# Setup split at its loads, and the lower stream's state copied ahead of the last two groups' stores

## The edit

The setup's loads count on two semaphores: the first 14 (EARLY) on `setup_loaded`, the other 38 on `weights_loaded`. VectorE's setup waits for the first 14 alone; the centring of the network's weights, and the turn of `bd2`, become `network_dve` and `network_pe`, which run behind VectorE's setup and behind TensorE's three table parts. ScalarE and TensorE wait for `network_ready` ahead of the first pass. In the `gat` passes SyncE waits for `last` and issues the copy `mgb <- mg` ahead of the stores of groups 100 and 101 instead of behind them.

```diff
@@ pass_sp, behind the walk: for c in range(G - 5, G)
                 if kind in MLP_IN:
+                    if c == G - 2:
+                        move_state(sp, kind)
                     store(0, c)
@@
-        def merge_sp(sp, kind):
+        def move_state(sp, kind):
+
             sp.wait_ge(sem("last"), order(kind) + 1)
             sp.dma_start(mgb[:, :], mg[64:128, :]).then_inc(sem("moved"), 16)
+
+        def merge_sp(sp, kind):
+            if kind not in MLP_IN:
+                move_state(sp, kind)
             sp.wait_ge(sem("merged"), order(kind) + 1)
@@ load_inputs
-            def load(dst, src, name="setup_loaded"):
+            def load(dst, src):
                 n[0] += 16
-                act.dma_start(dst, src).then_inc(sem(name), 16)
+                act.dma_start(dst, src).then_inc(sem("setup_loaded" if n[0] <= 16 * EARLY else "weights_loaded"), 16)
@@
-        LOADS = 6 + 1 + 2 + 1 + 4 + 2 * (8 + 2 + 1) + 3 + 3 + 2 * (1 + 1 + 1 + 4 + 1)
+        EARLY = 6 + 1 + 2 + 1 + 4
+        LOADS = EARLY + 2 * (8 + 2 + 1) + 3 + 3 + 2 * (1 + 1 + 1 + 4 + 1)
@@ setup_pe
+        def network_pe(pe):
+
+            pe.wait_ge(sem("network_centred"), 1)
             pe.matmul(ps[7][:, 0:1], bd2row[:, :], cst[0:1, CI:CI + 1], start=True, stop=True) \
                 .then_inc(sem("bd2_turned"), 1)
+            pe.wait_ge(sem("network_ready"), 1)
@@ setup_dve
-            dve.wait_ge(sem("setup_loaded"), 16 * LOADS)
+            dve.wait_ge(sem("setup_loaded"), 16 * EARLY)
...
-            for t, p in ((wd1, 7), (wd2, 128), (bd2row, 1)):
-                (centring: reduce, scale, add)
-            c(dve.tensor_scalar(wc["pt"][0:64, 0:64], wc["pt"][0:64, 0:64], -1.0, None, ALU.mult))
             dve.sem_inc(sem("amat_made"), 1)
...
-            dve.wait_ge(sem("bd2_turned"), 1)
-            c(dve.tensor_copy(pv4[:, 2:3], ps[7][:, 0:1]))
@@
+        def network_dve(dve):
+
+            c = dve_chain(dve)
+            dve.wait_ge(sem("weights_loaded"), 16 * (LOADS - EARLY))
+            (the same centring of wd1, wd2, bd2row, and the sign of wc["pt"])
+            dve.sem_inc(sem("network_centred"), 1)
+            dve.wait_ge(sem("bd2_turned"), 1)
+            c(dve.tensor_copy(pv4[:, 2:3], ps[7][:, 0:1]))
+            dve.sem_inc(sem("network_ready"), 1)
@@ the engines' programs
 tensor:  setup_pe; tables_pe x 3; +network_pe; windows_pe; passes
 vector:  setup_dve; +network_dve; windows_dve; passes
 scalar:  setup_act; tables_act x 3; +wait network_ready; passes
```

More of the change, by code:

```diff
@@ L1446, in setup_dve @@
             dve.sem_inc(sem("places_ready"), 1)
+        def network_dve(dve):
+            c = dve_chain(dve)
+            dve.wait_ge(sem("weights_loaded"), 16 * (LOADS - EARLY))
+            for t, p in ((wd1, 7), (wd2, 128), (bd2row, 1)):
+                v = t[:, :].rearrange("p (c f) -> p c f", c=2)
+                c(dve.tensor_reduce(mcol[0:p, :], v, AX, ALU.add))
+                c(dve.tensor_scalar(mcol[0:p, :], mcol[0:p, :], -1.0 / D, None, ALU.mult))
+                c(dve.tensor_tensor(v, v, mcol[0:p, :].unsqueeze(2).to_broadcast([p, 2, 64]), ALU.add))
+            c(dve.tensor_scalar(wc["pt"][0:64, 0:64], wc["pt"][0:64, 0:64], -1.0, None, ALU.mult))
+            dve.sem_inc(sem("network_centred"), 1)
+            dve.wait_ge(sem("bd2_turned"), 1)
+            c(dve.tensor_copy(pv4[:, 2:3], ps[7][:, 0:1]))
+            dve.sem_inc(sem("network_ready"), 1)
         def setup_act(act):
@@ L1618, in _ @@
                 tables_pe(pe, KINDS[0], q)
+            network_pe(pe)
             windows_pe(pe)
@@ L1632, in _ @@
             setup_dve(dve)
+            network_dve(dve)
             windows_dve(dve)
@@ L1647, in _ @@
                 tables_act(act, KINDS[0], q)
+            act.wait_ge(sem("network_ready"), 1)
             for kind in KINDS:
```

## The program it belongs to

```python
def _gat_conv(x, src, dst, num_nodes, W, a_s, a_d, heads, out_ch):
    h = (x @ W).reshape(-1, heads, out_ch)
    e = alpha_s[src] + alpha_d[dst]                  # alpha = (h * a).sum(-1)
    e = jnp.where(e > 0, e, NEG_SLOPE * e)
    m = jax.ops.segment_max(e, dst, num_segments=num_nodes)
    w = jnp.exp(e - m[dst])
    denom = jax.ops.segment_sum(w, dst, num_segments=num_nodes)
    return segment_sum((w / denom[dst])[:, :, None] * h[src], dst)
...
# point transformer: the network whose weights the setup centres
d = gelu(layer_norm(hood_coords @ Wd1 + bd1, g1, b1), approximate=False)
d = gelu(layer_norm(d @ Wd2 + bd2, g2, b2), approximate=False)
logits = w1[target] - w2[source] + d
out = segment_sum(softmax_over_target(logits) * (w3[source] + d), target)
...
x = _layernorm(x + gat(x)); x = _layernorm(x + tc(x))
x = _layernorm(x + pt(x));  x = _layernorm(x + lgconv(x))
```

## The kernel as it stood

| what | value |
|---|---|
| median of three runs | 6214.59 us (6213.06 to 6216.35) |
| profiled execution, its own time | 6224.51 us |
| profiled execution, span | 6222.7 us |
| mean granted TensorE clock | 0.843 |
| busy share of PE / PEld / DVE / ACT / POOL | 72% / 47% / 78% / 44% / 67% |
| SyncE issues the 51 zero stores of `spread` | from 2.01 to 78.76 us |
| setup's 25 gathers into `R`, median from issue to landing | 5.1 us |
| first scatter to `spread` starts | 125.76 us |
| first take of node rows after `gat1` starts | 1233.32 us |

### One profiled run, no edit

How to read it: one execution, slowest core, us unless ns; L and a number is a source line. 1 busy time by engine, 2 the same in 40 slices (tenths; PEclk the granted TensorE clock), 3 DMA queues, 4 the chain that set the end, 5 groups by cost and what they waited for, 6 DMA issues and landing times. The chain is left out here.

```text
span 6222.7 us, 96271 instructions
## 1 busy us (share of the span) xinstructions
PE 4490.0 (72%) x20660; PEld 2917.7 (47%) x20660; DVE 4827.7 (78%) x8346; ACT 2742.5 (44%) x4592; POOL 4169.2 (67%) x4380
## 2 busy tenths in 40 slices
PE   2577777647777774788888668888884777777597
PEld 1455545435555552454445334544443545454354
DVE  4788888648888885799999759999992999999601
ACT  1477777637777774233333323333331333333200
POOL 3777777567777774777777577777764777777400
PEclk9788888758888885899998879899985888888798
DMA  6666666446666662777776567777762777777576
GB/s 227 146 171 166 171 167 174 131 109 168 168 173 168 172 169 71 167 186 185 185 185 179 133 142 185 183 187 183 184 162 63 201 197 197 196 197 196 156 246 211
DMA packets 1543471, 1066.91 MB, mean 171 GB/s; under 512 B 746803, under 2 KB 1360185, under 8 KB 1543345
## 3 DMA queue, kind: packets, MB, share of 16 engines
q1 hardware_dynamic: 1061660, 592.99, 34.7%
q0 software_dynamic: 140192, 282.81, 20.2%
q10 hardware_dynamic: 341492, 189.66, 10.2%
HBM read 686.65 MB, written 463.12 MB: 185 GB/s over the span
## 5 line engine op out<-in xcount | busy, mean ns | idle before, releaser
L573 POOL DMA_INDIRECT rows<-table,ix x4080 | 3881.4, 951 | 1248.9 <-issue 1214.6
L599 PEld LDWEIGHTS ps<-cst,rows 128*128 128x128 f32 x4896 | 753.1, 227 | 494.8 <-issue 494.8
L834 ACT ACTIVATE rows<-ps 128x512 f32<-128x512 f32 x1020 | 607.1, 595 | 840.0 <-PE ps L651 816.6
L817 ACT ACTIVATE arg<-dl 128x512 f32<-128x512 f32 x510 | 319.5, 626 | 1472.0 <-DVE dl L765 1426.6
L723 DVE TENSOR_TENSOR_SCAN ex<-fl,ex,ps 128x512 f32<-128x512 bf16 x510 | 648.3, 1271 | 364.3 <-PE ps L608 363.2
L599 PE MATMUL ps<-cst,rows 128*128 128x128 f32 x4896 | 831.4, 322 | 0.0
L758 DVE TENSOR_TENSOR_SCAN Nx<-ps,Nx,fl 128x512 f32<-128x512 f32 x510 | 649.0, 1273 | 0.0
L798 DVE TENSOR_TENSOR_SCAN num<-ps,num,pv 128x512 f32<-128x512 f32 x510 | 648.4, 1271 | 0.0
L792 DVE TENSOR_TENSOR_SCAN den<-ps,den,wt 128x512 f32<-128x512 f32 x510 | 640.0, 1255 | 0.0
L597 PE MATMUL ps<-cst,rows 128*128 128x128 f32 x1632 | 318.6, 355 | 433.8 <-DMA rows<-table,ix 427.3
L651 PE MATMUL ps<-cst,num 128*128 128x128 f32 x2040 | 557.5, 289 | 0.0
(11 more groups left out here) (272 smaller groups left out, 7862.4 us busy)
## 6 DMA issues: line engine op xcount, KB each, us to landing
ends<-rows ACTq DMA_DIRECT2D x612, 256.0 KB
fl<-flags SPq DMA_DIRECT2D x1020, 128.0 KB
xd<-spread SPq DMA_DIRECT2D x1020, 128.0 KB
counts<-M SPq DMA_DIRECT2D x610, 200.0 KB
ends<-rows SPq DMA_DIRECT2D x408, 256.0 KB
rows<-table,ix POOLq DMA_INDIRECT x4080
TT<-counts SPq DMA_DIRECT2D x12, 3200.0 KB, 11.0
rows<-counts SPq DMA_DIRECT2D x12, 3200.0 KB, 11.7
```

The source lines that it names most:

```text
L573: pool.indirect_dma_start(out=Gt[s][:, j, h, :], out_offset=None, in_=table[:, :], in_offset=on_axis0(ix[s][:, k:k + 1])) \
L599: last = pe.matmul(cols, rows, ident, start=False, stop=(j == J - 1))
L834: act.activation(O[s][:, :, 2 * k:2 * k + 2, :], pN[:, :].rearrange("p (j c f) -> p c j f", j=2, c=2), ACT.Copy) \
```

## Forecast, written ahead of the run

The prediction took VectorE's chain to set setup's end and the late copy to delay each gat pass's merge. Setup's 23 us plus 7 for two passes made 30 us: 6185 us, likeliest range 6169 to 6200.

## Timing with the edit

The kernel needs nearly the same time, 0.40% less.

| | before | after |
|---|---|---|
| median of nine runs each | 6220.77 us (6213.06 to 6227.46) | 6195.25 us (6187.10 to 6208.19) |
| ratio, 95% interval | | 0.9960 (0.9951 to 0.9969) |
| profiled execution, its own time | 6224.51 us | 6187.10 us |
| its span | 6222.7 us | 6185.3 us |
| mean granted TensorE clock | 0.843 | 0.842 |

The kernel is 25 us faster (19 to 30 by the interval). The profiled execution after is the fastest of its nine, so the two profiles lie 37 us apart; they are used for where the time went, the medians for how much.

The account below looks back on a forecast made before the run.

Parts of the forecast that it names:

- 30 us in all, 6185 us: Whole kernel: 23 us from setup plus 7 us from two gat passes, 30 us sooner, ending at 6185 us.
- both mechanisms: Setup: VectorE no longer waits for the last weight load, 23 us; gat passes: state copied ahead of last stores, 7 to 8.
- the setup's term: Setup: store of starts issues 26 us sooner, less 3 us for SyncE's queue of zero stores: 23 us.
- the sum: Whole kernel: 23 us in setup plus 7 us in the gat passes, 30 us, giving 6185 us.
- With the split VectorE goes on at about 45 us: Setup: VectorE resumes at about 45 us instead of 91.02, does its small steps, then stops at the gathers into R.
- The gathers are in at about 79, and the store of starts issues at about 88: Setup: last gather ends at 74.10, lands at about 79; the store issues at about 88 instead of 114.5, 26 us sooner.
- Three us off for the zero stores still draining ahead of the store of starts; 23 us: Setup, SyncE's queue: zero stores issued until 78.8, perhaps drained near 92, cost 3 us of the 26, leaving 23.
- The centring and the windows work hide: Behind setup's places: both, put later, expected to hide under the 25 scatters and first gathers; no cost.
- The exponential follows the last evacuation, some 4 us sooner in each gat pass; the merged row and the network's tail move with it: Gat pass ends: copy first lets the exponential follow ScalarE's last evacuation; merged row's store and tail move; two passes 7 to 8 us.
- The way to a slower end: First pass: windows chain ends last and delays it, merged row lands no sooner: about 6228 us; chance of slower 0.03.

## Afterwards

### Why the prediction came out as it did

The main cause of the gain is the wait for the last weight load in setup. Before, VectorE stood 48.31 us until 91.02 for 52 loads of which only the first 14 were needed to start the first pass. With that one wait put back into the changed kernel the first scatter went from 105.8 to 123.6 us (125.8 before) and the kernel was 12 us faster than before instead of 25. With the setup's split alone it was 20 us faster (13 to 27), with the early copy of the state alone 6 to 7 (0 to 12), and the two together 25 (19 to 30): they add up within their intervals.

- *30 us in all, 6185 us.* Measured 25, at 6195.25. The sign and both mechanisms held; the time lies inside the stated range of 6169 to 6200, and the setup's term was sized too large. The three runs of before that the sum started from had a median 6 us under that of the nine (6214.59 and 6220.77), so the time missed by 10 us where the gain missed by 5.
- *With the split VectorE goes on at about 45 us.* It missed: it went on at 57.86, because the first 14 loads themselves landed late, 21.4 us after the issue of the last at 36.5. It cost nothing, since the next stop, for the gathers into `R`, ended only at 79.58.
- *The gathers are in at about 79, and the store of starts issues at about 88.* It issued at 88.76, with the cast at 79.58.
- *Three us off for the zero stores still draining ahead of the store of starts; 23 us.* This is the term that was mis-sized. From the store of starts to the load behind it took 7.53 us, not 1.65 as before, so 5.9 us were lost instead of 3, and the first scatter gained 20. For the zero stores alone the 3 us were about right: their last packets went out at 92.7 us, and with the flag stores issued later the store of starts took 4.86 us, 3.2 more than before. What the sum put at nothing are the flag stores (0.41 MB), which the change lets go out at 79 instead of 103: 170 of their 204 packets went out only behind the zero stores, until 95.6, and with them ahead the store of starts took 2.7 us more. Another queue did not help much: the same store on ScalarE's queue still took 6.3 us.
- The Trainium skill bears on this in "DMA: Bandwidth & Descriptors", section "Why a DMA increments its semaphore by 16 and not by 1": a copy issued by SyncE or ScalarE is spread over the largest number of engines, at most 16, that divides the slowest dimension of both its sides, and takes the lowest-numbered ones. By that page a store from 125 partitions would use 5 engines and one from 102 partitions 6, both of the same group: an estimate. The trace agrees with six for the flag stores: 34 of their 204 packets, a sixth, went out from 82.8 us on, and the other 170 had to wait for the zero stores. Which engines were late, and why the zero stores kept about three tenths of the 16 busy from 82 to 92.7 us, no run here shows. The same page, section "Queues, rings and completion order", says that the queues of SyncE and ScalarE are rings on the same engines, and the run with the store on ScalarE's queue agrees: it took 6.3 us against 7.5, its packets among those of the flag stores from SyncE's.
- *The centring and the windows work hide.* They did. The windows work ended at 139.62, and VectorE then stood 21.87 us for the first group's targets, as this row of the timeline with the change shows (26.26 us before):

```profile
161.73 1.28 DVE L725 TENSOR_TENSOR_SCAN ex<-fl,ex,ps 128x512 f32<-128x512 bf16 x1 [21.87 <-PE ps L610]
```

- *The exponential follows the last evacuation, some 4 us sooner in each gat pass; the merged row and the network's tail move with it.* It held, and so did its size. With the late copy the exponential starts 4.84 us behind the start of the last evacuation, in both passes and at either clock; with the copy first it stands directly behind the last evacuation, 0.49 to 0.56 us behind its start. So the copy is worth 4.3 us a pass and about 8.6 in two, against 7 to 8 forecast; the timed runs with the early copy alone give 6 to 7 us with an interval of 0 to 12, too wide to size it closer. From the first take to the next pass it is as long as before (93.1 and 93.4 us). From the ready state, the copy of the denominator into `mg`, to the first take it fell from 21.0 and 20.0 us in the two passes to 14.5 and 15.2. Of that 2.25 us in gat1 and 1.1 in gat2 are not the copy's: TensorE's granted clock behind the state was 0.50 (1.2 GHz) and in the mean 0.72 in the profile before and 1.00 (2.4 GHz) after, and the last evacuation came that much sooner.
- *The way to a slower end* (the windows work ends last, or the merged row lands no sooner behind the large stores) did not happen: the windows had 20 us to spare, and the merged row took as long as before from the exponential to the first take (10.7 us before, 10.8 with the change in gat1), so all of the gain ahead of it was kept.

### What to carry to other kernels

Where many loads count on one semaphore, the first reader waits for the last load: look what each reader needs, and split there; here one idle row of 48 us on VectorE showed it, and the gain ended at the next wait (the gathers, 10 us), which has to be priced from its own rows. A short copy on which a serial chain hangs goes ahead of bulk stores in an in-order engine's program. When work is moved ahead into a stretch where the DMA engines are still draining, price a small transfer by that stretch and not by what it took in a quiet one (1.7 us there, 7.5 here), and count the stores that the change itself sends into that stretch (the flag stores, 2.7 us here).

### What the runs showed of the hardware that was not expected

A 12 KB store took 7.5 us on SyncE's queue behind the zero and flag stores, and 6.3 us on ScalarE's, whose last load had been issued by 82.1 us and sent its packets until 91.1, while only three tenths of the DMA engines were busy (127 GB/s, against 331 to 455 GB/s in the 1.8 us from 80 us on): the mean share of the engines does not tell how long one small transfer waits. And the first 14 loads of the setup, issued by 36.5 us, were all in only near 57.9, while the zero stores went out.

TensorE's granted clock in the same 6 us behind the ready state of gat1 was 0.50 (1.2 GHz) in the profile before and 1.00 (2.4 GHz) in those of six other kernels, with the same work ahead of it in the program: in the 6 us before, TensorE had been busy for 2.79 us at 0.96 before, and for 2.75 us at 1.00 with the setup's split alone. The last evacuation came 2.25 us later at the lower clock, so that much of such a stretch can belong to the execution and not to the change.
